# Column mathematics of a layer norm on GpSimd instead of VectorE and ScalarE

### What is the reference?

```python
xn = layernorm(x)                                  # x: 16 x 2048 x 1024, fp32
normed = xn * rsqrt(max(sum(xn * xn), 1e-12))
counter = sum(relu(normed @ normed.T), axis=-1)    # per sequence
attn = concat([xn, softplus(counter @ W1 + b1)]) @ W2
ffn = gelu(xn @ U1 @ V1 + b1) @ U2 @ V2 + b2
out = x + attn + ffn
```

### Which lines change?

All column steps of a group run on GpSimd, 13 instructions in place of 11 and a square root. The reciprocal becomes a power of -1, the square root with its reciprocal a power of -1/2; the Newton step stays. Two fused steps are split in two. GpSimd computes groups 0 to 3 ahead of its weight loads and groups 4 to 7 behind them. ScalarE has no square root any more. The waits on column steps count to the new numbers.

```diff
     mv = sb("mv", [128, 32, 2])
     ru = sb("ru", [128, 4])
     usq = sb("usq", [128, 8, 8])
-    root = sb("root", [128, 8, 8])
+    mhalf = sb("mhalf", [128, 8])
+    mone = sb("mone", [128, 4])
     y0 = sb("y0", [128, 8])
     y1 = sb("y1", [128, 8])
     ysc = sb("ysc", [128, 8, 8])
...
+        def columns(G):
+
+            b, g = G // 4, G % 4
+            mean, var = mv[:, 4 * G:4 * G + 4, 0], mv[:, 4 * G:4 * G + 4, 1]
+            u, sq = usq[:, G, 0:4], usq[:, G, 4:8]
+            inv, r = ysc[:, G, 0:4], ysc[:, G, 4:8]
+            e.wait_ge(agg_done, 4 * G + 4)
+            e.tensor_scalar(out=u, in0=var, scalar1=1e-5, scalar2=None, op0=ALU.add).then_inc(col_done, 1)
+            e.wait_ge(col_done, col(G, 0))
+
+            e.tensor_tensor(out=ru[:, :], in0=u, in1=mone[:, :], op=ALU.pow).then_inc(col_done, 1)
+            e.wait_ge(col_done, col(G, 1))
+            e.tensor_tensor(out=ru[:, :], in0=var, in1=ru[:, :], op=ALU.mult).then_inc(col_done, 1)
+            e.wait_ge(col_done, col(G, 2))
+            e.tensor_scalar(out=sq, in0=ru[:, :], scalar1=float(D), scalar2=1e-12,
+                            op0=ALU.mult, op1=ALU.max).then_inc(col_done, 1)
+            e.wait_ge(col_done, col(G, 3))
+            e.tensor_tensor(out=y0[:, :], in0=usq[:, G, :], in1=mhalf[:, :], op=ALU.pow).then_inc(col_done, 1)
+
+            e.wait_ge(col_done, col(G, 4))
+            e.tensor_tensor(out=y1[:, :], in0=y0[:, :], in1=y0[:, :], op=ALU.mult).then_inc(col_done, 1)
+            e.wait_ge(col_done, col(G, 5))
+            e.tensor_tensor(out=y1[:, :], in0=y1[:, :], in1=usq[:, G, :], op=ALU.mult).then_inc(col_done, 1)
+            e.wait_ge(col_done, col(G, 6))
+            e.tensor_scalar(out=y1[:, :], in0=y1[:, :], scalar1=-0.5, scalar2=1.5,
+                            op0=ALU.mult, op1=ALU.add).then_inc(col_done, 1)
+            e.wait_ge(col_done, col(G, 7))
+            e.tensor_tensor(out=ysc[:, G, :], in0=y1[:, :], in1=y0[:, :], op=ALU.mult).then_inc(col_done, 1)
+            e.wait_ge(col_done, col(G, 8))
+            e.tensor_tensor(out=ru[:, :], in0=mean, in1=inv, op=ALU.mult).then_inc(col_done, 1)
+            e.wait_ge(col_done, col(G, 9))
+            e.tensor_scalar(out=bias[:, 4 * G:4 * G + 4], in0=ru[:, :], scalar1=-1.0, scalar2=None,
+                            op0=ALU.mult).then_inc(col_done, 1)
+            hi, lo = rhl[b][:, g, 0:8:2], rhl[b][:, g, 1:8:2]
+            e.tensor_copy(hi, r).then_inc(col_done, 1)
+            e.wait_ge(col_done, col(G, 11))
+            e.tensor_tensor(out=lo, in0=r, in1=hi, op=ALU.subtract).then_inc(col_done, 1)
+
...
         e.memset(cs16[:, :, :], 0.0).then_inc(zero_set, 1)
+        e.memset(mhalf[:, :], -0.5).then_inc(zero_set, 1)
+        e.memset(mone[:, :], -1.0).then_inc(zero_set, 1)
+        e.wait_ge(zero_set, 7)
+        for G in range(4):
+            columns(G)
 
         e.wait_ge(ld_x[7], 32)
         e.dma_start(out=u1sb.rearrange("p (c r) -> p c r", c=8), in_=u1v).then_inc(ld_u1, 16)
...
         e.dma_start(out=v2sb.rearrange("p (c d) -> p c d", c=2), in_=v2v).then_inc(ld_v2, 16)
+        for G in range(4, 8):
+            columns(G)
 
         e.wait_ge(norm_done, 32)
         for j in range(8):
...
     def scalar_program(e):
-        def roots(G):
-            e.wait_ge(col_done, col(G, 3))
-            e.activation(out=root[:, G, :], in_=usq[:, G, :], func=AFT.Sqrt).then_inc(root_done, 1)
-
         def norm(n):
             G, i = n // 4, n % 4
-            e.wait_ge(col_done, col(G, 8))
+            e.wait_ge(col_done, col(G, 10))
...
-        roots(0)
         for G in range(8):
             n = 4 * G
-            if G == 1 or G == 2:
-                roots(G)
             norm(n)
             norm(n + 1)
-            if 2 <= G < 7:
-                roots(G + 1)
             evict(n)
...
-        def columns(G):
-
-            b, g = G // 4, G % 4
-            mean, var = mv[:, 4 * G:4 * G + 4, 0], mv[:, 4 * G:4 * G + 4, 1]
-            u, sq = usq[:, G, 0:4], usq[:, G, 4:8]
-            inv, r = ysc[:, G, 0:4], ysc[:, G, 4:8]
-            e.wait_ge(agg_done, 4 * G + 4)
-            e.tensor_scalar(out=u, in0=var, scalar1=1e-5, scalar2=None, op0=ALU.add).then_inc(col_done, 1)
-            e.wait_ge(col_done, col(G, 0))
-            e.reciprocal(ru[:, :], u).then_inc(col_done, 1)
-            e.wait_ge(col_done, col(G, 1))
-            e.tensor_tensor(out=ru[:, :], in0=var, in1=ru[:, :], op=ALU.mult).then_inc(col_done, 1)
-            e.wait_ge(col_done, col(G, 2))
-            e.tensor_scalar(out=sq, in0=ru[:, :], scalar1=float(D), scalar2=1e-12,
-                            op0=ALU.mult, op1=ALU.max).then_inc(col_done, 1)
-
-            e.wait_ge(root_done, G + 1)
-            e.reciprocal(y0[:, :], root[:, G, :]).then_inc(col_done, 1)
-            e.wait_ge(col_done, col(G, 4))
-            e.tensor_tensor(out=y1[:, :], in0=y0[:, :], in1=y0[:, :], op=ALU.mult).then_inc(col_done, 1)
-            e.wait_ge(col_done, col(G, 5))
-            e.scalar_tensor_tensor(out=y1[:, :], in0=y1[:, :], scalar=-0.5, in1=usq[:, G, :],
-                                   op0=ALU.mult, op1=ALU.mult).then_inc(col_done, 1)
-            e.wait_ge(col_done, col(G, 6))
-            e.scalar_tensor_tensor(out=ysc[:, G, :], in0=y1[:, :], scalar=1.5, in1=y0[:, :],
-                                   op0=ALU.add, op1=ALU.mult).then_inc(col_done, 1)
-            e.wait_ge(col_done, col(G, 7))
-            e.scalar_tensor_tensor(out=bias[:, 4 * G:4 * G + 4], in0=mean, scalar=-1.0, in1=inv,
-                                   op0=ALU.mult, op1=ALU.mult).then_inc(col_done, 1)
-            hi, lo = rhl[b][:, g, 0:8:2], rhl[b][:, g, 1:8:2]
-            e.wait_ge(zero_set, 5)
-            e.tensor_copy(hi, r).then_inc(col_done, 1)
-            e.wait_ge(col_done, col(G, 9))
-            e.tensor_tensor(out=lo, in0=r, in1=hi, op=ALU.subtract).then_inc(col_done, 1)
-
...
                     stats(n)
-                    if n % 4 == 3:
-                        columns(n // 4)
...
-            e.wait_ge(col_done, col(G, 7))
+            e.wait_ge(col_done, col(G, 8))
             for i in range(4):
...
-                e.wait_ge(col_done, col(4 * b + q // 4, 10))
+                e.wait_ge(col_done, col(4 * b + q // 4, 12))
```

More of the change, by code:

```diff
@@ L20 @@
 NX = 8
-NCOL = 11
+NCOL = 13
 CHUNKS = []
@@ L162, in build_program @@
     col_done = sem("col_done")
-    root_done = sem("root_done")
     norm_done = sem("norm_done")
@@ L433, in rectify @@
             e.wait_ge(rrow_done, 4 * b + t + 1)
+            e.wait_ge(zero_set, 4)
             e.wait_ge(sim_done, N + 1)
```

### Where does the old version spend its time?

The page is one execution under the profiler, slowest core; times in us unless marked ns, Lnnn a source line. Parts: engine busy times, 40 slices in busy tenths (PEclk is TensorE's granted clock), DMA queues, the critical chain, the costliest instruction groups (busy, mean ns, idle before and its releaser), DMA issues.

```text
span 736.2 us, 10037 instructions; the slowest of 8 cores (732.2 to 736.2 us)
## 1 busy us (share of the span) xinstructions
PE 668.5 (91%) x3308; PEld 314.4 (43%) x3308; DVE 180.1 (24%) x456; ACT 350.5 (48%) x479; POOL 89.7 (12%) x59
## 2 busy tenths in 40 slices
PE   0786889799698999999999999999999999999997
PEld 0443444455343444444444444444444444444443
DVE  4673766633231111021011102101110210111021
ACT  1734244446706842780683278068337707503700
POOL 0040000008000012102201210220121022013000
PEclk9988999999899999999999999999999999999999
DMA  7669943518800023103202300320240031023002
GB/s 233 171 145 198 196 125 93 189 33 114 145 1 1 1 77 131 37 1 143 100 1 87 135 23 15 136 94 1 86 143 1 29 139 63 1 88 141 1 29 85
DMA packets 24297, 63.21 MB, mean 86 GB/s; under 512 B 2652, under 2 KB 7992, under 8 KB 24248
## 3 DMA queue, kind: packets, MB, share of 16 engines
q1 hardware_dynamic: 16024, 53.13, 21.2%
q0 software_dynamic: 8224, 9.44, 9.2%
HBM read 55.17 MB, written 16.79 MB: 98 GB/s over the span
## 4 chain that ended last, share of the span: by engine, by line
PE 84%; issue 4%; DVE 4%; ACT 4%; DMA 2%; DVEq 0%; SPq 0%; ACTq 0%
PE bank L623 15%; PE bank L613 15%; PE bank L642 15%; PE bank L636 15%; PE bank L558 13%; PE bank L601 4%; PE bank L648 4%; PE bank L533 2%; PE bank L575 1%; DMA w2sb<-x 1%; DVE bst L389 1%; DVE bst L390 1%; ACT xnfm L322 1%; ACT pfm L316 1%; DMA cs<-csum 1%
## 5 line engine op out<-in xcount | busy, mean ns | idle before, releaser
L378 ACT ACTIVATE vj<-bank,fb1c 128x512 bf16<-128x512 f32 x256 | 174.0, 688 | 76.9 <-PE bank L613 74.4
L623 PE MATMUL bank<-vj,u2sb 128*128 128x512 bf16 x512 | 150.9, 379 | 10.8 <-ACT vj L378 9.8
L613 PE MATMUL bank<-pfm,v1sb 128*128 128x512 bf16 x512 | 149.6, 379 | 0.2 <-issue 0.2
L558 PE MATMUL bank<-xnfm 128*128 128x512 bf16 (+3 forms) x640 | 140.8, 369 | 2.4 <-ACT xnfm L322 2.4
L302 POOL TENSOR_TENSOR xo<-xo,b2b 128x1024 f32<-128x1024 f32 x32 | 75.1, 2356 | 434.0 <-DMA xo<-x 434.0
L636 PE MATMUL bank<-w2sb,xnfm 128*128 128x512 bf16 x512 | 121.0, 379 | 0.0
L642 PE MATMUL bank<-w2sb,cf 128*128 128x512 bf16 x512 | 120.9, 379 | 0.0
L510 DVE TENSOR_TENSOR xo<-bank,xo 128x512 f32<-128x512 f32 x64 | 44.2, 691 | 203.8 <-PE bank L648 203.8
L558 PEld LDWEIGHTS bank<-xnfm 128*128 128x128 bf16 x640 | 62.2, 102 | 63.8 <-issue 16.3
L378 ACT ACT_TABLE_LOAD x7 | 9.0, 1283 | 166.7 <-PE bank L613 166.7
L623 PEld LDWEIGHTS bank<-vj,u2sb 128*128 128x128 bf16 x512 | 49.0, 98 | 75.0 <-issue 19.5
(11 more groups left out here) (55 smaller groups left out, 260.7 us busy)
## 6 DMA issues: line engine op xcount, KB each, us to landing
w2sb<-x SPq DMA_DIRECT2D x32, 512.0 KB, 5.4
xo<-x SPq DMA_DIRECT2D x32, 512.0 KB, 3.4
out<-xo SPq DMA_DIRECT2D x32, 512.0 KB, 2.6
w2sb<-W POOLq DMA_DIRECT2D x8, 512.0 KB, 17.2
v1sb<-V POOLq DMA_DIRECT2D x4, 512.0 KB, 19.2
u2sb<-U POOLq DMA_DIRECT2D x4, 512.0 KB, 36.7
crow<-cscr SPq DMA_DIRECT2D x8, 256.0 KB, 3.7
u1sb<-U POOLq DMA_DIRECT2D x1, 512.0 KB, 12.7
```

Source lines behind the costliest of these rows:

```text
L378: e.activation(out=vj[n % 4][:, :], in_=hbank[n % 3][:, :], func=AFT.Gelu_apprx_tanh, scale=1.0, bias=fb1c[:, fc:fc + 1]).then_inc(gelu_do ...
L558: inst = e.matmul(sbank[N % 4][:, 0:w], a[:, dc * 2048 + q * 128:dc * 2048 + (q + 1) * 128], a[:, dc * 2048 + c0:dc * 2048 + c0 + w], star ...
L613: inst = e.matmul(hbank[n % 3][:, :], v1sb[:, c * 4096 + fc * 128:c * 4096 + (fc + 1) * 128], pfm[k % 2][:, c * 512:(c + 1) * 512], start= ...
L623: inst = e.matmul(qbank[rc][:, :], u2sb[:, fc * 256 + rc * 128:fc * 256 + (rc + 1) * 128], vj[n % 4][:, :], start=(fc == 0), stop=(fc == 31))
```

### How long did it take before?

| | |
|---|---|
| runs | 737.99, 738.46, 820.22 us |
| profiled execution | 737.72 us; span of the slowest core 736.2 us |
| busy share | TensorE 91%, ScalarE 48%, VectorE 24%, GpSimd 12% |
| similarity stage | about 27 to 219 us of the span |
| granted clock of TensorE, 40 to 60, 60 to 80 and 140 to 160 us | 0.84, 0.87 and 0.83 |
| column steps of the fourth group on VectorE | 57.33 to 60.40 us, 0.16 to 0.20 us each |
| GpSimd memset of 128x64 | 0.15 us |
| first normalisation on ScalarE (line 316) | starts at 17.74 us |
| weight loads issued by GpSimd | from 43.93 us |

### Faster or slower?

Faster: a run takes 2.8% less time than it did.

| | before | after |
|---|---|---|
| median of 10 runs each | 738.15 us | 717.67 us |
| ratio, 95% interval | | 0.9722 [0.9711, 0.9733] |
| span of the profiled core | 736.2 us | 717.4 us |
| first similarity chunk of the 8 cores | 25.88 to 27.50 us | 29.46 to 31.71 us |

A forecast was written before the change was run, and what follows sets the result against it. The prediction took TensorE to bound the kernel, but not everywhere in the similarity stage. From 738.5 us it took 21 us for waits and cold restarts and added 3 us at the start: 721 us, range 712 to 732.

The forecast's parts named there:

- 21.3 us of TensorE's waits: Similarity stage, 27 to 180 us: waits for normalisations 11.4, rectified chunks 5.2, an eviction 4.7 us; some 17 us to go.
- two or three cold restarts: Similarity stage: matmuls at the lower granted clock after a pause, about 1.7 us each, expected to go with the waits.
- one root for all three waits: Similarity stage: all three waits come from the next group's square root standing ahead of ready evictions in ScalarE's program order.
- The price at the start: First group, where all is serial: eleven dependent GpSimd steps, two of them powers, and the table load stays; 3 us later.
- The step without a power: GpSimd column steps in the first group: estimated at 0.3 to 0.5 us each, more for a power.
- GpSimd's slowness: From the third group on: hidden, with about ten microseconds between statistics and the transposes that need them.
- The weight loads: GpSimd's weight loads, issued later by the change: due only near 220 us, so they cost nothing.

### Why was the prediction right?

**The main cause.** The gain comes for the most part from ScalarE's program order. The root of the next group waited there for that group's statistics and held back evictions whose transposes had long ended. With only the root left out (the scales are then not the reference's), and every column step still on VectorE, the kernel took 719.19 us against 737.51: 18.3 us, where the whole change gave 20.5. Two long waits of TensorE are gone in that run, 6.6 us for a normalisation and 4.7 us for an eviction, and the chunk behind each took 3.62 us before and takes 1.89 us: 14.7 us together. The second of them in the trace before:

```profile
143.57 0.21 ACT L309 ACTIVATE root<-usq 128x8 f32<-128x8 f32 x1 [7.76 <-DVE usq L407]
...
144.94 0.37 PE L588 MATMUL bank<-identf,rsr 128*16 128x128 f32 x1 [4.65 <-ACT xnfm L322]
145.10 3.62 PE L558 MATMUL bank<-xnfm 128*128 128x512 bf16 x8
```

The rest of the 18.3 us has other sources. The start is 0.6 us earlier (median of the cores), VectorE no longer stops for the root (0.4 us in a middle group, and a slow chunk goes with it, see the end), and TensorE's wait for the column sums fell from 5.6 to 3.7 us (median of the cores), for a reason that no run shows. Some 14 us for ScalarE's order is therefore an estimate. The counter-run agrees in direction: with the root put back on ScalarE and all else on GpSimd the kernel took 747.73 us, and TensorE waited 18.1 us for normalisations.

**The size.** The forecast was 721 us from 738.5 - 21 + 3; measured were 717.67 us. Of 21.3 us of TensorE's waits between 27 and 180 us, 17 were to go, and two or three cold restarts (chunks at the lower clock after a pause) with them, 4 us in the sum. Counted from the first similarity chunk to the last column sum, since the later start moves waits in time, all waits of TensorE fell from 30.1 to 14.3 us: 15.8 us less. Three chunks that took 3.62, 3.45 and 3.62 us take 1.89 us: 5.0 us less; from 60 to 100 us the granted clock was 0.89 before and 1.00 after. So both terms were about right. With the start 3.8 us later they make 17.0 of the 20.5 us; the remaining 3.5 us were not traced.

**The step that was wrong: one root for all three waits.** The prediction put all 21.3 us down to the square root. In the trace 12.6 us stood behind a root that waited: 6.6 and 1.4 us for normalisations and 4.7 us for the eviction. Another 3.4 us for normalisations, at the beginning of the stage, stay the same with the root left out and after the change. The 5.2 us for rectified chunks come from VectorE's own block of column steps, about 3 us per group: with the root left out they stayed, 5.7 us against 5.2 us; only with the columns on GpSimd did they shrink, to 1.5 us and a new wait of 1.1 us. The error did not reach the sum because the change takes the root and the columns away together. So the change has two gains. From 719.19 to 717.67 us, although its first chunk begins 4.3 us later than with the root left out (medians of the cores 30.5 and 26.1 us), freeing VectorE is worth about 4.3 + 1.5 = 6 us, an estimate across two sets of runs.

**The price at the start.** 3 us were forecast. The first chunk begins 3.8 us later (median of the cores 26.7 us before, 30.5 us after). The step without a power was estimated well, about 0.35 us from start to start; the powers took 1.04 us for 128x4 and 1.66 us for 128x8.

**Slow steps off the path cost nothing.** GpSimd's slowness was to be hidden from the third group on, and this held. The group's column steps now take 6.6 us (15.05 to 21.67 us in the first group) in place of 3.1 us on VectorE and ScalarE. Yet TensorE's waits for normalisations, counted from the first chunk on, are 3.4 us, as in the run with the root left out and the columns on VectorE. The groups of instructions of GpSimd after, to 225 us:

```profile
L295 POOL TENSOR_TENSOR y<-usq,mhalf 128x8 f32<-128x8 f32 x8 | 13.4, 1673 | 1.2
...
L288 POOL TENSOR_TENSOR ru<-usq,mone 128x4 f32<-128x4 f32 x8 | 8.3, 1039 | 1.2
...
L298 POOL TENSOR_TENSOR y<-y 128x8 f32<-128x8 f32 x8 | 1.6, 203 | 1.4 <-POOL y L295 0.4
```

A product of 128x8 takes 203 ns here and took 167 ns on VectorE. The Trainium skill, GPSIMD Engine Reference, section Engine selection, advises VectorE for elementwise work, GpSimd being about twice as slow with two inputs; at this size the trace shows 1.2 times, and the advice does not decide where the slower engine is off the path. On the path it does: with the one power on GpSimd and VectorE waiting for it, the kernel took 733.01 us, since VectorE stood 1.9 us per group.

**The weight loads.** The change issues them later (69 us in place of 44 us), which was to cost nothing. This held as far as it was tested: with them issued one group earlier, at 49 us, the ratio to the kernel before was 0.9720, and 0.9722 for the change. It is no licence to move them at will: behind all column steps they made the kernel 722.59 us.

### What carries over to other kernels?

Look in each engine's program order for an instruction that waits on a later stage's input ahead of work that is ready; a root of 0.21 us there cost some 14 us here. Moving such a step to an idle engine paid although the steps became slower (6.6 us per group in place of 3.1 us); it paid far less where a busy engine waited for it in its own order (733.01 us). Undo the parts one at a time: moving the columns off VectorE while the root stayed on ScalarE made the kernel slower (747.73 us), since ScalarE then waited for the slower engine.

### What had not been expected of the hardware

**One table load fewer.** Groups of ScalarE's table loads, before and after:

```profile
L345 ACT ACT_TABLE_LOAD x7 | 9.0, 1283 | 0.1
L378 ACT ACT_TABLE_LOAD x7 | 9.0, 1283 | 166.7 <-PE bank L613 166.7
L309 ACT ACT_TABLE_LOAD x1 | 1.3, 1283 | 14.8 <-DVE usq L407 14.8
```

```profile
L414 ACT ACT_TABLE_LOAD x7 | 9.0, 1283 | 167.9 <-PE bank L613 167.9
L386 ACT ACT_TABLE_LOAD x6 | 7.7, 1283 | 0.1
L357 ACT ACT_TABLE_LOAD x1 | 1.3, 1283 | 21.3 <-POOL bias L309 21.3
```

The load at the first normalisation stays, but the first exponential (line 386, 345 before) no longer needs one. This saved no time that shows: behind the counter features, for which the exponentials are, ScalarE stood 26.4 us before its next work. The Trainium skill, ScalarE: Activation LUTs, section Table sets: the hidden batching unit, says that a square root after an exponential costs a second load, since they lie in different sets, and that the logarithm and exponential share one; the counts agree.

**A pause can cost twice.** Behind some pauses TensorE ran at the lower clock. One chunk shows it in three kernels; in the kernel before the change:

```profile
85.26 0.38 PE L575 MATMUL bank<-vj,rhl 128*128 128x512 bf16 x1 [2.65 <-DVE vj L435]
85.47 3.45 PE L558 MATMUL bank<-xnfm 128*128 128x512 bf16 x8
```

Here the pause was 2.65 us, the eight matmuls took 3.45 us, and the granted clock in them was 0.52. Where VectorE waited for the power it was 3.85 us, 3.28 us and 0.55; with the root left out 2.36 us, 1.89 us and 1.00. The pauses were the same within 0.02 us on all eight cores, and on all eight the chunk was slow before the change and fast with the root left out. So 0.3 us less of a pause came with 1.6 us less in the matmuls behind it. The length of the pause does not settle it alone: behind a later pause of 2.55 us before the change the chunk was slow on two of the eight cores.

**The clock beside heavy loads.** With the weight loads run beside the last chunks the granted clock was 0.81 on cores 4 to 7 from 192 to 196 us, between the 0.5 behind a pause and the 1.00 of other stretches; eight matmuls took 2.27 us there on core 6. TensorE's last pause on that core had ended at 180.27 us. The loads alone do not explain it: cores 0 to 3 ran at 1.00 in the same stretch with the same DMA share, and so did the changed kernel's profiled core from 104 to 120 us with a share of 1.08 to 1.20. No run here shows why.
